# A two-stage attention and mixture-of-experts block: the schedule of its first sixteen steps and of its first routed tiles is rearranged

## The chip, the cores and the metric

The kernel runs on one core of a Trainium2 chip. The metric is the device time of one execution in microseconds (us), the median of three runs. A core has five engines that work at once and synchronize by semaphores: TensorE (PE in the profile; its weight loads are PEld), VectorE (DVE), ScalarE (ACT), GpSimd (POOL) and SyncE (SP), which here only issues DMAs. ACT and POOL issue DMAs too.

## What is computed

Four batches of 512 tokens with 512 features. Stage one is an attention whose softmax runs over the features; stage two sends every token to 2 of 8 experts.

```python
def _L0_xattn_ref(q, k, attn_mask, key_padding_mask, qc_score, Wq, bq, Wk, bk):
    qp = jnp.einsum('bsh,oh->bso', q, Wq) + bq
    kp = jnp.einsum('bth,oh->bto', k, Wk) + bk
    scores = jnp.einsum('bsh,bth->bst', qp, kp) * scaling
    scores = scores * qc_score
    scores = jnp.where(mask, -jnp.inf, scores)
    return jax.nn.softmax(scores, axis=-1)
...
x = x + jnp.tanh(g_xattn[0]) * _L0_xattn_ref(ctx_512, ctx_512, mask_SxS2_bk1, mask_BxS2_bf0, _layernorm(x, axis=-1), ...)
x = x + jnp.tanh(g_ffn[0]) * _L0_ffn_ref(_layernorm(x, axis=-1), ...)
```

`_L0_ffn_ref` takes sigmoid(x Wg), picks two experts per token, and adds w * W2(silu(W1 x) * W3 x) of both. Everything is fp32 in value: the kernel splits each weight and activation into a high and a low part and multiplies hi*hi, hi*lo and lo*hi.

## The kernel before

**Stage one** has 16 steps, one for each tile of 128 tokens. In step s, DVE forms the scores of tile s (`scores`, L664), their bias (`score_bias`, L675), its share of the weight splits (`split_lo`, L826), the layernorm statistics of a later tile (`first_stats`, L655) and the residual of tile s (`residual`, L687). ACT takes the exponential (L525), splits weights into their high parts (`split_hi`, L563), squares (L531), copies transposes (L540) and, every fourth step, the projected queries and keys (`project`, L520). POOL turns variances into reciprocal roots (`row_scales`, L395), centres the row of tile s-1 (`normed`, L410), does its share of the splits (L415) and, when a group of tiles has been routed, scatters one table entry per token and choice into `slot_table` in DRAM (`enter_slots`, L422; 32 scatters, 20 of them in stage one). PE forms scores and masks of the next tile, some idle matmuls (`spin`, L910), the transposes (L917), the projection (L888) and the router logits (L927). SP stores each finished row (`store_x1`, L318), waits until it has landed and loads the row of six tiles later into the same buffer (`reuse_x`, L314): `x_row` has a ring of six.

Weights come in 24 units. `SPLITS` says how many a step splits, `LO_BY_POOL` which low parts POOL makes, `LOADS` after which step a weight load is issued, `SCATTERS` and `LATE_SCATTERS` in which step or routed tile POOL issues which scatters.

**Stage two** walks a list of 39 routed tiles of 128 rows. SP reads the entries of a tile into `slot` (`load_slots`, L334). POOL gathers the rows (`gather`, L435). PE transposes them (`gathered`, L965), multiplies with W1 and W3 (`hidden`, L977 to L979), transposes the gated result (L989) and multiplies with W2 (`output`, L1004 to L1006). ACT copies the high part (L577), takes tanh (L585) and weights the result (`weighted_rows`, L598); DVE makes low parts (L805, L822) and the gate (L811, L814). POOL adds the rows into the output by an accumulating indirect DMA (`add_rows`, L454). The two result buffers `y` come free when the add two tiles earlier has landed. The list is made in two parts: the first 13 tiles from the first 10 tiles of tokens, the other 26 after the last group of six tiles has been routed (`router_ranks`, `router_weights`, `router_slots`, `list_tiles(1)` on DVE, `positions` on PE), whose 12 scatters stand in `LATE_SCATTERS`.

All orders are written by hand in one loop per engine; each engine does its list in that order.

## Time and profile before

| what | us |
|---|---|
| median of 3 runs (341.7 to 344.6) | 343.01 |
| profiled execution, its own time | 343.01 |
| span, first to last instruction | 341.2 |
| PE / PEld busy | 281.3 / 205.6 |
| DVE / POOL / ACT busy | 193.1 / 189.3 / 127.5 |

The span is one execution, told from its first to its last instruction; 1.8 us of the execution's time lie around it. Stage one takes the first 121 us, up to the first load of a routed tile's entries; PE starts the first routed tile at 130.75 us and the last at 325.94.

### The profile page before, as it was taken

Reading aid. Unit: us, or ns where it says so; the run is one execution under the profiler, and the core shown is the slowest. Engines: PE = TensorE matmul, PEld = TensorE weight load, DVE = VectorE, ACT = ScalarE, POOL = GpSimd, SP = SyncE. Lnnn points to the kernel's source line nnn. Section 1 sums busy time; section 2 is a strip of 40 time slices with the busy share of each in tenths; the row PEclk is TensorE's granted clock in tenths of the full one; section 3 lists DMA queues with packets and bytes.
Section 4 is the critical chain, followed back from the end, with each engine's and each line's share of the span. In section 5 each row is a group of like instructions: output and inputs, shape, how many; then the busy total and the mean of one; then the engine's idle time right before and its main releaser. Section 6 shows DMA issues by size and latency. Waiting matters only on the chain.

```text
span 341.2 us, 5162 instructions
## 1 busy us (share of the span) xinstructions
PE 281.3 (82%) x1311; PEld 205.6 (60%) x1316; DVE 193.1 (57%) x495; ACT 127.5 (37%) x239; POOL 189.3 (55%) x192
## 2 busy tenths in 40 slices
PE   3689985699637229679979999999999999999980
PEld 1134552344323227468857888888888888888860
DVE  3696969987999405963433454454545444454430
ACT  2677764447316514031321333223332333323320
POOL 4196987187744633176785554556545635654313
PEclk9989998569878557898997999999999999999997
DMA  7997988469995234244795666467666555865344
GB/s 225 318 404 283 306 316 270 142 161 158 204 205 133 61 97 121 62 61 66 68 107 89 113 122 117 77 119 128 121 101 119 107 108 78 158 104 102 55 62 61
DMA packets 27026, 48.69 MB, mean 143 GB/s; under 512 B 9524, under 2 KB 10296, under 8 KB 25976
## 3 DMA queue, kind: packets, MB, share of 16 engines
q0 software_dynamic: 9760, 20.49, 36.5%
q1 hardware_dynamic: 14408, 15.04, 14.8%
q10 hardware_dynamic: 2832, 12.85, 13.5%
q8 instruction: 13, 0.21, 0.3%
q14 instruction: 13, 0.11, 0.1%
HBM read 28.51 MB, written 19.85 MB: 142 GB/s over the span
## 4 chain that ended last, share of the span: by engine, by line
DMA 41%; issue 24%; POOL 12%; DVE 9%; PE 8%; POOLq 2%; ACT 1%; SPq 1%; ACTq 0%
DMA out<-rows,slot 28%; DMA out<-rows 8%; POOL rows L435 5%; POOL out L454 3%; POOL slot_table L422 3%; PE bank L888 2%; PE bank L910 2%; DMA rows<-in_x 1%; DMA rows<-xn_rows,slot 1%; DMA w_hi<-in_ctx_t 1%; PE bank L927 1%; POOLq L446 1%; DMA slot_table<-entry,slot_index 1%; DVE rows L687 1%; PE bank L895 1%
## 5 line engine op out<-in xcount | busy, mean ns | idle before, releaser
L454 POOL DMA_INDIRECT out<-rows,slot x39 | 62.0, 1590 | 71.8 <-DMA out<-rows,slot 36.8
L977 PE MATMUL bank<-w_hi,xt_hi 128*128 x156 | 66.3, 425 | 0.1
L805 DVE TENSOR_TENSOR xt_lo<-bank,xt_hi 128x512 fp32r<-128x512 f32 x39 | 27.0, 692 | 66.4 <-ACT xt_hi L577 66.4
L978 PE MATMUL bank<-w_lo,xt_hi 128*128 x156 | 62.3, 400 | 0.0
L979 PE MATMUL bank<-w_hi,xt_lo 128*128 x156 | 61.9, 397 | 0.0
L435 POOL DMA_INDIRECT rows<-xn_rows,slot x39 | 39.1, 1003 | 22.4 <-issue 16.7
L598 ACT ACTIVATE rows<-bank,slot 128x512 f32<-128x512 f32 x39 | 26.8, 687 | 53.9 <-PE bank L1006 44.4
L585 ACT ACTIVATE rows<-bank 128x256 f32<-128x256 f32 x39 | 15.0, 384 | 85.3 <-PE bank L979 85.3
L422 POOL DMA_INDIRECT slot_table<-entry,slot_index x32 | 33.1, 1034 | 20.0 <-issue 13.1
L811 DVE SCALAR_TENSOR_TENSOR rows<-rows,bank 128x256 f32<-128x256 f32 x39 | 16.4, 420 | 42.4 <-ACT rows L585 42.3
L1004 PE MATMUL bank<-w_hi,gt_hi 128*128 x78 | 31.4, 402 | 5.6 <-DVE gt_lo L822 5.6
L979 PEld LDWEIGHTS bank<-w_hi,xt_lo 128*128 128x128 f32 x156 | 30.2, 194 | 6.6
L977 PEld LDWEIGHTS bank<-w_hi,xt_hi 128*128 128x128 f32 x156 | 30.5, 195 | 5.5 <-issue 0.5
L978 PEld LDWEIGHTS bank<-w_lo,xt_hi 128*128 128x128 f32 x156 | 30.6, 196 | 5.0
L1006 PE MATMUL bank<-w_hi,gt_lo 128*128 x78 | 31.0, 397 | 0.0
L1005 PE MATMUL bank<-w_lo,gt_hi 128*128 x78 | 30.9, 396 | 0.0
L965 PE MATMUL bank<-ident,rows 128*128 128x128 f32 x156 | 24.9, 285 | 6.4 <-DMA rows<-xn_rows,slot 6.3
L965 PEld LDWEIGHTS bank<-ident,rows 128*128 128x128 f32 x156 | 20.0, 146 | 11.4 <-DMA rows<-xn_rows,slot 6.9
L927 PE MATMUL bank<-wg_sb,w_hi 128*128 128x8 f32 x120 | 17.4, 272 | 10.5 <-ACT w_hi L540 10.4
L927 PEld LDWEIGHTS bank<-wg_sb,w_hi 128*128 128x128 f32 x120 | 16.4, 210 | 15.6 <-ACT w_hi L540 14.7
L563 ACT CAST w_hi<-w_lo 128x1024 fp32r<-128x1024 f32 x24 | 24.3, 1037 | 3.8 <-PE bank L927 2.0
L577 ACT CAST xt_hi<-bank 128x512 fp32r<-128x512 f32 x39 | 22.5, 578 | 6.9 <-PE bank L965 6.9
(128 smaller groups left out, 447.9 us busy)
## 6 DMA issues: line engine op xcount, KB each, us to landing
w_lo<-in_w ACTq DMA_DIRECT2D x8, 1024.0 KB, 6.6
xn_rows<-w_hi SPq DMA_DIRECT2D x17, 256.0 KB, 5.7
rows<-in_x SPq DMA_DIRECT2D x16, 256.0 KB, 4.5
out<-rows SPq DMA_DIRECT2D x16, 256.0 KB, 6.4
w_lo<-in_w ACTq DMA_DIRECT2D x8, 512.0 KB, 12.1
w_hi<-in_ctx_t SPq DMA_DIRECT2D x4, 256.0 KB, 4.1
slot<-slot_table SPq DMA_DIRECT2D x39, 1.0 KB, 2.0
rows<-xn_rows,slot POOLq DMA_INDIRECT x39, 4.3
```

Source lines behind the costliest of these rows:

```text
L422: pool.indirect_dma_start(out=table[:, :], out_offset=bass.IndirectOffsetOnAxis(ap=slot_index[:, g % 2, t, c:c + 1], axis=0), in_=entry[:, ...
L435: pool.indirect_dma_start(out=xg[:, i % XG, :], out_offset=None, in_=xn_rows[0:SPARE + P * READY[segment(i)], :], in_offset=bass.IndirectO ...
L454: pool.indirect_dma_start(out=out[0:SPARE + P * READY[segment(i)], :], out_offset=bass.IndirectOffsetOnAxis(ap=slot[:, i, 0:1].bitcast(U32 ...
L805: dve.tensor_tensor(xt_lo[:, i % 2].rearrange("p k s -> p (k s)"), ps_x[i % 2][:], xt_hi[:, i % 2].rearrange("p k s -> p (k s)").bitcast(F32),
L927: mm = pe.matmul(ps_l[:, t * E:(t + 1) * E], normed_columns(tile)[:, k, :], wg_sb[:, k, :], start=(k == 0), stop=(k == KC - 1))
L965: mm = pe.transpose(ps_x[i % 2][:, k * P:(k + 1) * P], xg[:, i % XG, k * P:(k + 1) * P], ident[:])
L977: pe.matmul(ps_h[i % 2][:], xt_hi[:, i % 2, k, :], hi, start=(k == 0), stop=False)
L978: pe.matmul(ps_h[i % 2][:], xt_hi[:, i % 2, k, :], lo, start=False, stop=False)
L979: mm = pe.matmul(ps_h[i % 2][:], xt_lo[:, i % 2, k, :], hi, start=False, stop=(k == KC - 1))
L1004: pe.matmul(ps_o[i % 2][:], gt_hi[:, cols], hi, start=(c == 0), stop=False)
L1005: pe.matmul(ps_o[i % 2][:], gt_hi[:, cols], lo, start=False, stop=False)
L1006: mm = pe.matmul(ps_o[i % 2][:], gt_lo[:, cols], hi, start=False, stop=(c == FC - 1))
```

## The change

It rewrites the tables and moves pieces in every engine's list. Stage one: statistics are taken two tiles ahead instead of three, and POOL's reciprocal roots one tile ahead instead of two; ten splits on POOL instead of eight; three idle matmuls a step instead of five, behind the transposes and the projection instead of ahead of them; scatters start at step 8 instead of 9. The turn to stage two: SP loads the entries of all 13 first tiles before the last two stores of finished rows, where it loaded 4, stored one, loaded 9; the last tile's transposed columns lie in the buffer of tile 12 (which the third gather overwrites) instead of tile 14, so the third gather waits for the last router logits. Routed tiles: one order for all on PE, and the last router work spread over four tiles, its scatters from tile 2 to 6 instead of 1 to 7.

```diff
-    SPLITS = (1, 1, 2, 2, 1, 2, 1, 2, 1, 1, 1, 2, 1, 1, 1, 2)
-    LO_BY_POOL = (0, 1, 2, 4, 6, 7, 9, 10)
+    SPLITS = (1, 1, 2, 1, 2, 1, 2, 1, 2, 1, 2, 1, 1, 1, 1, 2)
+    LO_BY_POOL = (0, 1, 2, 4, 5, 7, 8, 10, 12, 14)
...
-    SCATTERS = {9: (0, 0, 3), 10: (0, 3, 6), 11: (0, 6, 9), 12: (0, 9, 12), 13: (1, 0, 4), 14: (1, 4, 8)}
-    LATE_SCATTERS = {1: (2, 0, 2), 2: (2, 2, 4), 3: (2, 4, 6), 4: (2, 6, 8), 5: (2, 8, 10), 6: (2, 10, 11), 7: (2, 11, 12)}
-    SPINS = 5
+    SCATTERS = {8: (0, 0, 3), 9: (0, 3, 6), 10: (0, 6, 9), 11: (0, 9, 12), 12: (1, 0, 2), 13: (1, 2, 5), 14: (1, 5, 8)}
+    LATE_SCATTERS = {2: (2, 0, 2), 3: (2, 2, 5), 4: (2, 5, 8), 5: (2, 8, 10), 6: (2, 10, 12)}
+    SPINS = 3
...
-            row = x_row(TILES - 2) if tile == TILES - 1 else early(12, 1)
+            row = x_row(TILES - 4) if tile == TILES - 1 else early(12, 1)
...
-                if step == TILES:
-                    for i in range(4):
-                        load_slots(i)
                 if 1 <= step <= TILES:
                     store_x1(step - 1)
...
                 if step == TILES - 1:
-                    listed(0)
-                elif step == TILES:
-                    for i in range(4, FIRST[1]):
-                        load_slots(i)
-            listed(1)
-            for i in range(FIRST[1], LIST):
-                load_slots(i)
+                    load_segment(0)
+            load_segment(1)
...
-                    pool.wait_ge(s_ve1, step + 3)
+                    pool.wait_ge(s_ve1, step + 2)
...
                     row_done(TILES - XR + i)
+                    if i == 2:
+                        pool.wait_ge(s_logits, TILES)
...
-            router_tanh(len(GROUPS) - 1)
             for i in range(LIST):
                 hidden_tanh(i)
                 if i > 0:
                     weighted_rows(i - 1)
+                else:
+                    router_tanh(len(GROUPS) - 1)
...
-                if step + 3 < TILES:
-                    first_stats(step + 3)
+                if step + 2 < TILES:
+                    first_stats(step + 2)
...
-            router_ranks(last)
             for i in range(LIST):
                 gate_rows(i)
                 if i + 2 < LIST:
                     gathered_lo(i + 2)
-                if i == 0:
-                    router_weights(last)
                 gated_transposed(i)
                 if i == 0:
+                    router_ranks(last)
+                elif i == 1:
+                    router_weights(last)
+                elif i == 2:
                     router_slots(last)
-                elif i == 1:
+                elif i == 3:
                     list_tiles(1)
...
                 if step % NT == 2 and step // NT + 1 < B:
                     project(step // NT + 1)
                     projected += 1
+                if step < TILES - 2:
+                    spin(projected)
...
                 if i == 0:
                     logits(TILES - 1)
-                    gathered(2)
-                elif i == 1:
-                    gate_transpose(0)
-                    positions(len(GROUPS) - 1)
-                    gathered(3)
-                    output(0, last)
-                    gate_transpose(1)
                 else:
                     output(i - 1, last)
-                    if i + 2 < LIST:
-                        gathered(i + 2)
-                    gate_transpose(i)
+                if i + 2 < LIST:
+                    gathered(i + 2)
+                if i == 1:
+                    positions(len(GROUPS) - 1)
+                gate_transpose(i)
```

PE in step 3 and 4 of stage one, before: scores and masks of the next tile (L895, L903, L904), then five idle matmuls (L910), then the transposes (L917), then the logits (L927).

```order
27 L927 MATMUL bank<-wg_sb,w_hi 128x8 x4
28 L895 MATMUL bank<-w_hi 128x512
29 L903 MATMUL bank<-w_hi,ident_bf 128x512
30 L904 MATMUL bank<-w_hi,ident_bf 128x512
31 L910 MATMUL bank<-w_hi,ident_bf 128x512 x5
32 L917 MATMUL bank<-ident,w_hi 128x128 x4
33 L927 MATMUL bank<-wg_sb,w_hi 128x8 x4
```

PE now, from the end of step 2 into step 3: transposes are L911, the projection L882, idle matmuls L904 with x3, logits L921, scores L889, masks L897 and L898.

```order
20 L911 MATMUL bank<-ident,w_hi 128x128 x4
21 L882 MATMUL bank<-w_hi 128x512 x2
22 L904 MATMUL bank<-w_hi,ident_bf 128x512 x3
23 L921 MATMUL bank<-wg_sb,w_hi 128x8 x4
24 L889 MATMUL bank<-w_hi 128x512
25 L897 MATMUL bank<-w_hi,ident_bf 128x512
26 L898 MATMUL bank<-w_hi,ident_bf 128x512
```

The transposes and the projection moved ahead of the idle matmuls.

POOL at the turn of the stages, before: two gathers, the last tile's root and centring (L389, L395, L410), then the third and further gathers.

```order
94 L435 DMA rows<-xn_rows,slot 128x512 [waits s_x1_out5,s_xn,s_slot_in1]
95 L389 TENSOR_SCALAR variances<-sqsum 128x1 [waits s_sq]
96 L395 TENSOR_TENSOR rstds<-variances,minus_half 128x1 [waits s_ve2]
97 L410 TENSOR_SCALAR rows<-rows,nmean,rstds 128x512 [waits s_rstd,s_x1_out1,s_xn]
98 L435 DMA rows<-xn_rows,slot 128x512 [waits s_x1_out0,s_xn,s_slot_in2]
99 L435 DMA rows<-xn_rows,slot 128x512 [waits s_x,s_slot_in3]
```

POOL there now:

```order
98 L431 DMA rows<-xn_rows,slot 128x512 [waits s_x1_out5,s_xn,s_slot_in1]
99 L383 TENSOR_SCALAR variances<-sqsum 128x1 [waits s_sq]
100 L389 TENSOR_TENSOR rstds<-variances,minus_half 128x1 [waits s_ve2]
101 L404 TENSOR_SCALAR rows<-rows,nmean,rstds 128x512 [waits s_rstd,s_x1_out1,s_xn]
102 L431 DMA rows<-xn_rows,slot 128x512 [waits s_x1_out0,s_logits,s_xn,s_slot_in2]
```

The order is the same, but the third gather has a new wait, `s_logits`, which PE raises for the last tile only after the whole first product of routed tile 0; PE's own list has the transposes of that gather ahead of everything of routed tile 1.

## Rows read from the trace of the kernel before

**Rows 1.** Busy time by stretch: PE, PEld, DVE, ACT, POOL, PE clock, DMA share, GB/s

```profile
188.00:332.00 144.00, 142.89 (x718) 119.19 (x717) 68.95 (x151) 46.51 (x90) 73.59 (x56) 1.00 0.62 106
62.00:75.00 13.00, 12.05 (x45) 5.98 (x46) 12.24 (x34) 5.90 (x11) 7.00 (x8) 0.51 0.48 143
```

**Rows 2.** Timeline of DVE in stage one: start, us, line, [idle before, releaser]

```profile
37.14 0.74 DVE L664 SCALAR_TENSOR_TENSOR w_hi<-rows,mv,bank 128x512 f32<-128x512 f32 x1
41.25 0.74 DVE L664 SCALAR_TENSOR_TENSOR w_hi<-rows,mv,bank 128x512 f32<-128x512 f32 x1
45.81 0.69 DVE L655 BATCH_NORM_STATS2 bn<-rows 128x6 f32<-128x512 f32 x1 [1.55 <-DMA rows<-in_x]
48.13 0.74 DVE L664 SCALAR_TENSOR_TENSOR w_hi<-rows,mv,bank 128x512 f32<-128x512 f32 x1
50.84 0.69 DVE L655 BATCH_NORM_STATS2 bn<-rows 128x6 f32<-128x512 f32 x1 [1.00 <-DMA rows<-in_x]
66.30 0.74 DVE L664 SCALAR_TENSOR_TENSOR w_hi<-rows,mv,bank 128x512 f32<-128x512 f32 x1
89.27 0.74 DVE L664 SCALAR_TENSOR_TENSOR w_hi<-rows,mv,bank 128x512 f32<-128x512 f32 x1
100.27 0.75 DVE L664 SCALAR_TENSOR_TENSOR w_hi<-rows,mv,bank 128x512 f32<-128x512 f32 x1
```

**Rows 3.** Timeline of DVE and of POOL, 56 to 60 us

```profile
56.70 2.40 DVE L730 SCALAR_TENSOR_TENSOR wts<-rank,sig 128x48 f32<-128x48 f32 x1
56.70 2.34 POOL L415 TENSOR_TENSOR w_lo<-w_lo,w_hi 128x1024 fp32r<-128x1024 f32 x1
```

**Rows 4.** Timeline of POOL: scatters of stage one

```profile
69.90 1.24 POOL L422 DMA_INDIRECT slot_table<-entry,slot_index  x1 [0.19 <-issue]
76.41 1.08 POOL L422 DMA_INDIRECT slot_table<-entry,slot_index  x1 [0.17 <-issue]
114.10 1.44 POOL L422 DMA_INDIRECT slot_table<-entry,slot_index  x1 [0.31 <-issue]
```

**Rows 5.** Timeline of PE and ACT in step 10: transposes, copy of the projected keys

```profile
79.29 0.60 PE L917 MATMUL bank<-ident,w_hi 128*128 128x128 f32 x4
81.64 0.69 ACT L520 ACTIVATE w_hi<-bank,bqk_sb 128x512 f32<-128x512 f32 x1 [0.17 <-PE bank L888]
```

**Rows 6.** Line L422, 114 to 115 us: the last scatter of stage one

```profile
DMA to landing us min/median/max: 5.8/5.8/5.8
```

**Rows 7.** Timeline of SP: loads of entries

```profile
121.42 4.13 SPq L334 DMA_DIRECT2D slot<-slot_table  x4
```

**Rows 8.** Timeline of PE and POOL, routed tiles 0 to 2

```profile
131.44 0.95 POOL L435 DMA_INDIRECT rows<-xn_rows,slot  x1 [0.69 <-PE bank L965]
134.52 0.95 PE L927 MATMUL bank<-wg_sb,rows 128*128 128x8 f32 x8
146.05 0.64 PE L977 MATMUL bank<-w_hi,xt_hi 128*128 x1
```

**Rows 9.** Line L435, 128 to 129 us: the third gather

```profile
DMA to landing us min/median/max: 3.5/3.5/3.5
```

**Rows 10.** Timeline of POOL: late scatters and adds of routed tiles

```profile
144.52 1.00 POOL L422 DMA_INDIRECT slot_table<-entry,slot_index  x1 [6.86 <-DVE slot_index L768]
161.33 1.61 POOL L454 DMA_INDIRECT out<-rows,slot  x1 [1.25 <-DMA out<-rows,slot]
167.12 1.60 POOL L454 DMA_INDIRECT out<-rows,slot  x1 [0.30 <-DMA out<-rows,slot]
```

**Rows 11.** Timeline of ACT: weighted rows of tiles 5 and 8

```profile
176.24 0.69 ACT L598 ACTIVATE rows<-bank,slot 128x512 f32<-128x512 f32 x1 [3.74 <-DMA out<-rows,slot]
192.66 0.69 ACT L598 ACTIVATE rows<-bank,slot 128x512 f32<-128x512 f32 x1 [0.98 <-PE bank L1006]
```

**Rows 12.** Line L454, 167 to 168 us: the add of routed tile 3

```profile
DMA to landing us min/median/max: 9.0/9.0/9.0
```

**Rows 13.** Line L454, 256 to 345 us: adds of late tiles

```profile
DMA to landing us min/median/max: 4.6/4.8/5.0
```

33 lines of the change are left out of this document (16 added, 17 removed).

## The prediction

> **What bounds the kernel now.** I read the busy times by stretch first. From 188 us on PE is busy 142.89 of 144 us at a granted clock of 1.00 [rows 1]: routed tiles 9 to 38 follow each other at what PE can do, and nothing in the change touches their work. From the weighted rows of tile 8 (192.66 [rows 11]) to the end of the span are 148.5 us that I take over unchanged. So the question is when the weighted rows of tile 8 come. Ahead of them lie stage one, up to the first load of a routed tile's entries at 121.42 (I call this moment X [rows 7]), and the start of the routed loop, 71.2 us from X to 192.66. In stage one the timeline of DVE shows what ends each step. In the routed loop the timelines of POOL and ACT count: ACT's weighted rows of tile 5 wait 3.74 us for an add to land [rows 11], PE stops behind them.
>
> **Stage one, part by part.** I write T9 for the start of step 9 on DVE and so on. Up to T6 = 41.25 I expect no shift: the waits there are for ACT's exponential behind the projection of step 2, whose queries and keys come a little earlier now, but three idle matmuls and the logits stand between them and the next scores.
>
> *Statistics two tiles ahead.* In steps 6 and 7 DVE waited 1.55 and 1.00 us for a row still on its way from DRAM [rows 2]. SP's ring of store, landing and load is unchanged, and each row is now wanted a step later, four us or more. Both waits go. Step 6 took 6.88 us (41.25 to 48.13); a step without wait or split takes 4.11 (37.14 to 41.25), so a split costs 6.88 - 1.55 - 4.11 = 1.22. Step 6 now has no split: it falls to 4.1, a gain of 2.8. Between T7 and T9 (18.2 us, 48.13 to 66.30) the 1.00 of waiting goes, one split moves from step 8 into step 7 (nothing in sum), and about 1.1 comes: step 7's exponential stands behind the projection of step 6, that behind the transposes, and these behind POOL's centred row, which was hidden by the wait for DRAM and is not any more. T9 comes at 63.6, 2.7 earlier.
>
> *Scatters from step 8, ten splits on POOL, roots one tile ahead.* This is what takes the gain back. Step 9's and 10's centred rows on POOL now stand behind three scatters each, and one split. POOL's first scatter starts 0.6 us after T9 (it started 3.6 after it, 69.90 against 66.30 [rows 2, 4]). One round of three scatters, root and centred row is 6.5 us (69.90 to 76.41 [rows 4]). A split by POOL is 2.4 [rows 3]. Two rounds and a split: 15.4, less the small gap behind the last, 15.1. So the centred row of tile 9 is ready at T9 + 15.7. PE's transposes and projection for the last batch take 2.4 from there (79.29 to 81.64 [rows 5]); from ACT's copy of the keys (81.64 [rows 5]) to T12 (89.27 [rows 2]) it is 7.6, router work and all. T12 = T9 + 15.7 + 2.4 + 7.6 = T9 + 25.7 where it was T9 + 23.0: 2.7 lost, T12 stays at 89.3. Roots one tile ahead bind in the same place: step 11's bias waits for POOL until T9 + 13.6, some 2 us late, which this longer chain covers. Step 12 loses one of two splits: T13 1.2 earlier.
>
> *The last scatters.* Before, the last one started at 114.10, 13.8 after T13 = 100.27 [rows 2, 4], as POOL had eight left for steps 13 and 14. Now six are left and POOL keeps pace: T13 + 5.2 (step 13, now with statistics) + 3.6 (squares, root, centred row) + 2.6 (two scatters ahead of the third) = T13 + 11.4, a gain of 2.4. It lands 5.8 later [rows 6]. SP then loads entries at once instead of behind the store of a centred row: 0.4. X comes 1.2 + 2.4 + 0.4 = 4.0 earlier, at about 117.5. I keep 0 to 7 for this: 7 if the centred row does not hold up steps 9 to 11, 0 if stores and scatters in flight hold POOL a step longer.
>
> *A rule against it.* While POOL made a low part (2.34 us), a DVE operation that reads two small tiles in SBUF began with it and took 2.40 [rows 3]. One of POOL's eight splits met such an operation; two more splits cost by this row at most 2 / 8 x 2.3 = 0.6, which I leave within the range. The Trainium skill (SBUF - State Buffer, "Who interferes with whom") says the two engines share one read interface as an exclusive lock, so by it each further split may cost up to its whole length, 4.7 for two.
>
> **The turn to the routed tiles.** The third gather now waits for the last logits. PE runs them behind the whole first product of tile 0 and starts them at 134.52, X + 13.1 [rows 7, 8]; they end at X + 14.1. POOL takes up a gather some 0.75 after PE's part (0.69 of waiting at 131.44 [rows 8]), and the rows land 3.5 later [rows 9]: X + 18.4. PE has the transposes of that gather next, ahead of tile 1, so it stands still for 4.2 us where it went straight on. SP is not worse: 13 entry loads at 1.03 each (4.13 for four [rows 7]) put the store of row 15 at X + 13.5, and ACT's first tanh waits for its landing until about X + 17, under the same stall. Against that, the two stalls of the old order in tile 1 (1.2 and 1.8) go. Adding up the products at the lower clock, tile 2 starts at X + 26.7, where it was 146.05, X + 24.6 [rows 7, 8]: 2.1 later.
>
> *Late scatters.* The last router work is spread over tiles 0 to 2, so the first of the 12 late scatters can start at X + 35.5 instead of X + 23.1 (144.52 [rows 10]). It stands ahead of the add of tile 1 on POOL, which waited for nothing of the kind. One tile with two scatters takes POOL 5.8 (161.33 to 167.12 [rows 10]); with three it takes 7.1. The adds of tiles 1 to 5 then start at X + 38.1, 45.2, 52.3, 58.1 and 63.9. An add landed 9.0 us after its start in this stretch [rows 12] and 4.8 later on [rows 13]. Weighted rows of tile 7 wait for the add of tile 5: X + 68.7 to 72.9, and PE's 4.8 a tile (718 matmuls in 144 us [rows 1], 24 to a tile) puts those of tile 8 at X + 74.5 to 77.6. They were at X + 71.2. The start of the loop is 3.3 to 6.4 longer; I take 5, as the packing of POOL's DMAs there is as dense as where 9.0 was measured.
>
> The second part of the list is not late: the last late scatter starts at X + 62, its entries are there by X + 71, and the gather of tile 13 is due only at X + 75.
>
> **The sum.** -4.0 + 5.0 = +1.0 on a span of 341.2 and, with the 1.8 around it, on the profiled execution's 343.01, which is also the median: 344.0, rounded. Stage one gains about what the first routed tiles lose.
>
> **The rivals.** *Gain kept (faster).* Adds land in 5 us, since the scatters come later but the gathers ahead of them are fewer, so the loop costs 3.3; and steps 9 to 11 are not held up by the centred row, so X comes 7 earlier. 343.0 + 3.3 - 7 = 339.3 or less. For it: DMA share was only 0.62 over the long stretch [rows 1], and the waits for rows are plainly removed. Against: POOL's list from 69.90 on has hardly a gap.
>
> *The clock (slower).* Two idle matmuls fewer in every step leave PE with more idle time. After its idle stretch in step 7 it ran 62 to 75 at 0.51, that is at 1.2 GHz instead of 2.4, busy 12.05 of 13 [rows 1]. At the lower level one step's PE work fills about 7 us even with three idle matmuls, against 4.1 to 5.1 that DVE needs. If two further steps fall to it, 2 us each: 348.0. It decides once PE's list is longer than DVE's. The Trainium skill (TensorE: Matmul & The Clock Gate, "Part 1: The HAM clock gate") has the low rate as the default that activity lifts; the trace agrees, with 0.51 there. For it speaks the count of idle matmuls, against it that they end up in the same gaps.
>
> *Scatters held back (slower).* Three scatters a tile on top of gather and add push landings past 9 us, and stage one gains less than 2: 343.0 + 6.4 - 1.5 = 347.9, up to 350 if the add of tile 5 lands 2 later still.
>
> **How the numbers follow.** One per cent, 3.4 us, is about what a measurement of this kernel can tell from no change: bounds 339.6 and 346.4. My forecast that the two halves cancel has 0.45; the gain kept 0.18; the clock 0.17; scatters held back 0.20. The range from 338.5 to 350.0 takes in the ends of both terms, -7 + 3.3 and -0.5 + 7, and leaves out about 0.1 on either side. Faster 0.18, same 0.45, slower 0.37.
>
> **What would show it.** The waits for rows from DRAM at DVE's statistics are gone; T9 is near 63.6 and T12 near 89; the first entry load is near 117.5; PE stands 4 us ahead of the third gather's transposes; POOL's first late scatter starts 35 us after the first entry load; ACT waits for adds in the weighted rows of tiles 3 to 7; tile 8's weighted rows come 76 us after the first entry load. I am wrong if PE's clock is low in more of stage one, if the scatters of stage one wait in POOL's queue, or if the loop from tile 9 on is not 4.8 a tile.

## The result: 2.5 per cent slower

The changed kernel took 350.79 us (median of 4 runs, 350.27 to 351.55), the kernel before 342.36 in runs on the same chip (341.0 to 344.6). The ratio is 1.0252, with a 95% interval of 1.0208 to 1.0297. The forecast of 344.0 was wrong: the time lies above the range, whose upper end was 350.0, and the change is a loss where no measurable difference was forecast.

In the profiled execution the span grew from 341.2 to 351.5, by 10.3 us. Where it came from can be read at the two cuts of the prediction:

| | before | forecast | after |
|---|---|---|---|
| X, first entry load | 121.42 | 117.5 (4.0 earlier) | 122.65 (1.2 later) |
| X to the weighted rows of tile 8 | 71.2 | 76.2 (5 more) | 80.0 (8.8 more) |
| from there to the end of the span | 148.5 | 148.5 | 148.9 |

The three differences, 1.2 + 8.8 + 0.3, are the 10.3 us. The last row of the table held: routed tiles 9 to 38 are what they were, and all of the error is in the first two, 5.2 and 3.8 us.

### Stage one in the profile after

The timeline of VectorE at the starts of steps 6, 7, 9, 11 and 12, and the wait ahead of step 11's normalisation (compare [rows 2]; columns as there):

```profile
40.65 0.74 DVE L658 SCALAR_TENSOR_TENSOR w_hi<-rows,mv,bank 128x512 f32<-128x512 f32 x1
44.65 0.74 DVE L658 SCALAR_TENSOR_TENSOR w_hi<-rows,mv,bank 128x512 f32<-128x512 f32 x1
...
63.04 0.74 DVE L658 SCALAR_TENSOR_TENSOR w_hi<-rows,mv,bank 128x512 f32<-128x512 f32 x1
...
75.72 0.73 DVE L658 SCALAR_TENSOR_TENSOR w_hi<-rows,mv,bank 128x512 f32<-128x512 f32 x1
...
85.56 0.16 DVE L677 RECIPROCAL rden<-prob_sum 128x1 f32<-128x1 f32 x1 [4.99 <-ACT bank L520]
...
92.22 0.74 DVE L658 SCALAR_TENSOR_TENSOR w_hi<-rows,mv,bank 128x512 f32<-128x512 f32 x1
```

Step 6 takes 4.0 us instead of 6.88, and the waits for rows from DRAM are gone. Step 9 starts at 63.04, 3.3 us earlier than before; the forecast was 63.6. Then the gain is lost in three steps: step 12 starts at 92.22, 2.9 us later than before. The 4.99 us at 85.56 is step 11 waiting for its exponential, and that stands behind the projection of the last batch. The chain that leads there runs over GpSimd and VectorE together (timeline, both engines, in order of time; compare [rows 3, 4]):

```profile
63.43 1.25 POOL L416 DMA_INDIRECT slot_table<-entry,slot_index  x1 [6.68 <-DVE slot_index L762]
64.68 1.21 DVE L820 TENSOR_TENSOR w_lo<-w_lo,w_hi 128x1024 fp32r<-128x1024 f32 x1
64.98 1.75 POOL L416 DMA_INDIRECT slot_table<-entry,slot_index  x1 [0.30 <-issue]
...
70.06 2.36 POOL L409 TENSOR_TENSOR w_lo<-w_lo,w_hi 128x1024 fp32r<-128x1024 f32 x1
70.33 3.16 DVE L820 TENSOR_TENSOR w_lo<-w_lo,w_hi 128x1024 fp32r<-128x1024 f32 x1
72.58 1.88 POOL L416 DMA_INDIRECT slot_table<-entry,slot_index  x1 [0.16 <-issue]
...
78.31 1.81 POOL L404 TENSOR_SCALAR w_hi<-rows,nmean,rstds 128x512 f32<-128x512 f32 x1 [0.20 <-POOL rstds L389]
78.35 1.22 DVE L820 TENSOR_TENSOR w_lo<-w_lo,w_hi 128x1024 fp32r<-128x1024 f32 x1
```

Read the durations in pairs. A scatter is 0.96 us when nothing is beside it and a centred row 0.77; beside a split on VectorE (L820) they take 1.75, 1.88 and 1.81. Between 60 and 122 us seven of GpSimd's operations (four scatters, two roots, one centred row) are stretched in this way, by 6.4 us in sum; before it was three, by 2.1 us. A split of VectorE takes 3.16 us beside one of GpSimd's. The centred row of tile 9 is done at 80.12, T9 + 17.1 instead of T9 + 15.7. The Trainium skill (SBUF — State Buffer, "Who interferes with whom") says that a VectorE instruction with two inputs in SBUF contends with a GpSimd instruction that reads SBUF; a split reads two tiles, and the centred row beside it agrees, 1.81 against 0.77.

What TensorE makes of the late row (its timeline; compare [rows 5]):

```profile
80.17 1.11 PE L911 MATMUL bank<-ident,w_hi 128*128 128x128 f32 x4 [4.18 <-POOL w_hi L404]
81.08 2.93 PE L882 MATMUL bank<-w_hi 128*128 128x512 f32 x4
```

TensorE stood for 4.18 us, its granted clock was 0.60 from 80.1 to 84.0 us (1.00 in the same work before), and the projection behind took 2.93 us where it took 1.88 before. And the end of stage one, last scatter and first entry load (compare [rows 4, 7]), with the two stretched scatters ahead:

```profile
103.55 2.07 POOL L416 DMA_INDIRECT slot_table<-entry,slot_index  x1 [0.28 <-issue]
...
112.86 1.79 POOL L416 DMA_INDIRECT slot_table<-entry,slot_index  x1 [0.31 <-issue]
114.96 0.96 POOL L416 DMA_INDIRECT slot_table<-entry,slot_index  x1 [0.30 <-issue]
```

```profile
122.65 13.97 SPq L334 DMA_DIRECT2D slot<-slot_table  x13
```

### The turn and the loop in the profile after

The third gather, the stall of TensorE for it, and the first product of tile 2 (timelines of GpSimd and TensorE; compare [rows 8, 9]):

```profile
137.52 1.08 POOL L431 DMA_INDIRECT rows<-xn_rows,slot  x1 [8.05 <-PE bank L921]
141.68 1.12 PE L959 MATMUL bank<-ident,rows 128*128 128x128 f32 x4 [4.95 <-DMA rows<-xn_rows,slot]
...
149.17 0.49 PE L971 MATMUL bank<-w_hi,xt_hi 128*128 x1
```

Gather at X + 14.9 (forecast 14.85), stall 4.95 (4.2), tile 2 at X + 26.5 (26.7). Then the first late scatter and the adds of tiles 1, 2 and 4 (timeline of GpSimd; compare [rows 10]):

```profile
157.56 1.00 POOL L416 DMA_INDIRECT slot_table<-entry,slot_index  x1 [4.72 <-DVE slot_index L762]
160.16 1.61 POOL L450 DMA_INDIRECT out<-rows,slot  x1 [0.30 <-issue]
...
167.55 1.60 POOL L450 DMA_INDIRECT out<-rows,slot  x1 [0.64 <-ACT rows L591]
...
180.39 1.61 POOL L450 DMA_INDIRECT out<-rows,slot  x1 [0.30 <-issue]
```

X + 34.9 for the scatter (forecast 35.5), X + 37.5, 44.9 and 57.7 for these adds (38.1, 45.2, 58.1): the issue times are right to 0.6 us. Not so the landings. ScalarE's weighted rows (timeline) wait for them:

```profile
177.15 0.69 ACT L591 ACTIVATE rows<-bank,slot 128x512 f32<-128x512 f32 x1 [8.44 <-DMA out<-rows,slot]
184.48 0.69 ACT L591 ACTIVATE rows<-bank,slot 128x512 f32<-128x512 f32 x1 [5.89 <-DMA out<-rows,slot]
191.73 0.69 ACT L591 ACTIVATE rows<-bank,slot 128x512 f32<-128x512 f32 x1 [3.65 <-DMA out<-rows,slot]
...
202.64 0.69 ACT L591 ACTIVATE rows<-bank,slot 128x512 f32<-128x512 f32 x1 [0.99 <-PE bank L1001]
```

Before, tile 5 waited 3.74 us [rows 11], and tile 6 waited longer, for the add of tile 4:

```profile
183.40 0.69 ACT L598 ACTIVATE rows<-bank,slot 128x512 f32<-128x512 f32 x1 [5.71 <-DMA out<-rows,slot]
```

From issue to landing the adds of tiles 1 to 5 now took 6.6, 9.5, 9.8, 11.3 and 7.8 us. The forecast used 9.0, the add of tile 3 before [rows 12]. The add of tile 4 before was issued at 172.91 and released the weighted rows at 183.40, so it took about 10.4: 11.3 is little more than that. All seven adds between 160 and 200 us (the group by line), then the one of tile 4:

```profile
L450 POOL DMA_INDIRECT out<-rows,slot x7: 1596/1605/1612, 160.2 to 198.5; - x7
...
DMA to landing us min/median/max: 4.9/7.8/11.3
```

```profile
DMA to landing us min/median/max: 11.3/11.3/11.3
```

TensorE stood 5.25 us for the rows behind such a wait, and then ran at a lower granted clock, 0.50 from 180.0 to 185.4 us. The stretches show it (columns: window, its length, busy us of each engine, granted clock, DMA share, GB/s; compare [rows 1]):

```profile
62.00:75.00 13.00, 12.64 (x42) 7.21 (x41) 11.95 (x30) 7.59 (x14) 10.07 (x9) 0.58 0.44 120
...
202.64:346.00 143.36, 140.06 (x700) 116.05 (x698) 66.61 (x146) 45.76 (x88) 73.74 (x56) 1.00 0.60 102
```

```profile
172.65:182.65 10.00, 4.75 (x15) 3.40 (x15) 2.19 (x5) 1.45 (x3) 7.86 (x8) 0.81 0.92 70
182.65:192.65 10.00, 9.80 (x43) 7.92 (x41) 2.29 (x5) 2.47 (x5) 5.21 (x5) 0.85 0.91 119
```

In the two stretches from 172.65 on the DMA engines are busy 0.92 and 0.91 of the time while they move only 70 and 119 GB/s; later they are busy 0.60 for 102. The kernel before had such a stretch too, with its adds and two scatters a tile:

```profile
171.42:181.42 10.00, 7.79 (x38) 6.26 (x38) 3.04 (x7) 1.83 (x4) 7.96 (x7) 0.96 0.98 103
```

So a high share does not by itself tell the long loop from the short one. Nor do more packets fill the engines, as the counts say (10 us of the changed kernel, then the 143.36 us after 202.64):

```profile
DMA packets 391, 0.70 MB, mean 70 GB/s; under 512 B 137, under 2 KB 137, under 8 KB 390
```

```profile
DMA packets 9202, 14.67 MB, mean 102 GB/s; under 512 B 3777, under 2 KB 3777, under 8 KB 9190
```

The later stretch has about 640 packets in 10 us, and more small ones. By share and count (390 packets at 91.6%, 6303 at 58.4% of 16 engines) a packet of the queue that GpSimd feeds takes 0.38 us in the first stretch and 0.21 in the later one. Why packets last longer there is not shown.

### The profile page after: what moved, and what is told of

The parts are those of the page before. It is cut to its first block, busy times and chain, and to the rows that moved or that the text cites. A ratio compares the mean times of both kernels' runs of the same rounds, so it can differ in the third digit from the quotient of the medians.

```text
span 351.5 us, 5188 instructions
## 1 busy us (share of the span) xinstructions
PE 289.7 (82%) x1324; PEld 210.3 (60%) x1330; DVE 193.0 (55%) x493; ACT 128.2 (36%) x239; POOL 197.7 (56%) x193
## 4 chain that ended last, share of the span: by engine, by line
DMA 28%; issue 25%; POOL 17%; PE 15%; DVE 10%; POOLq 2%; ACT 2%; SPq 0%; ACTq 0%; DVEq 0%
DMA out<-rows,slot 23%; POOL slot_table L416 5%; POOL rows L431 5%; POOL out L450 3%; PE bank L882 3%; DMA rows<-xn_rows,slot 2%; PE bank L889 2%; PE bank L904 2%; PE bank L921 2%; DVE rows L681 1%; POOLq L442 1%; DMA w_hi<-in_ctx_t 1%; PE bank L911 1%; PE bank L959 1%; POOL rstds L389 1%
## 5 line engine op out<-in xcount | busy, mean ns | idle before, releaser
L973 PE MATMUL bank<-w_hi,xt_lo 128*128 x156 | 62.3, 399 | 0.0
L431 POOL DMA_INDIRECT rows<-xn_rows,slot x39 | 40.0, 1025 | 27.0 <-issue 16.8
L416 POOL DMA_INDIRECT slot_table<-entry,slot_index x32 | 35.4, 1105 | 24.3 <-DVE slot_index L762 16.0
L591 ACT ACTIVATE rows<-bank,slot 128x512 f32<-128x512 f32 x39 | 26.8, 687 | 60.8 <-PE bank L1001 38.1
L959 PE MATMUL bank<-ident,rows 128*128 128x128 f32 x156 | 25.7, 291 | 11.3 <-DMA rows<-xn_rows,slot 11.3
L959 PEld LDWEIGHTS bank<-ident,rows 128*128 128x128 f32 x156 | 20.9, 150 | 16.5 <-DMA rows<-xn_rows,slot 11.5
L904 PE MATMUL bank<-w_hi,ident_bf 128*128 128x512 bf16 x81 | 26.9, 449 | 2.9 <-ACT w_hi L515 2.6
L409 POOL TENSOR_TENSOR w_lo<-w_lo,w_hi 128x1024 fp32r<-128x1024 f32 x10 | 23.7, 2368 | 0.0
```

The source lines that it names most:

```text
L416: pool.indirect_dma_start(out=table[:, :], out_offset=bass.IndirectOffsetOnAxis(ap=slot_index[:, g % 2, t, c:c + 1], axis=0), in_=entry[:, ...
L431: pool.indirect_dma_start(out=xg[:, i % XG, :], out_offset=None, in_=xn_rows[0:SPARE + P * READY[segment(i)], :], in_offset=bass.IndirectO ...
L904: pe.matmul(ps_q[:], ident_bf[:], attn_neg[:, 0, :], start=True, stop=True)
L959: mm = pe.transpose(ps_x[i % 2][:, k * P:(k + 1) * P], xg[:, i % XG, k * P:(k + 1) * P], ident[:])
L973: mm = pe.matmul(ps_h[i % 2][:], xt_lo[:, i % 2, k, :], hi, start=False, stop=(k == KC - 1))
```

## The experiments

Two questions stood after the result. Why did a step 9 that came 3.3 us earlier end in a first entry load that came 1.2 us later? And what of the loop's 8.8 us belongs to which part of the change? I call the start of the entry loads X and the weighted rows of tile 8 W8. Each kernel was profiled once; ratios are to runs of the kernel before on the same chip in the same session. Runs of one kernel spread more in these sessions (341 to 353 us for the kernel before) than in the first comparison, so the steps in the profile say more than a ratio near one. The changed kernel itself was not run again in them, and the kernel before had medians of 346.7 to 348.2 us there, against 342.36 in the first comparison. So what an edit saves can't be read off by subtracting its ratio from 1.0252.

### The halves of the change

**Stage one alone**: the kernel before with the tables, the statistics, roots and idle products of the changed stage one. The table of weight loads, `LOADS`, is part of the change too: two loads come a step later and one a step earlier.

```diff
-    SPLITS, LO_BY_POOL, LOADS, SCATTERS, SPINS   (of before)
+    SPLITS, LO_BY_POOL, LOADS, SCATTERS, SPINS   (of the change)
...
-                if step + 3 < TILES:
-                    first_stats(step + 3)
+                if step + 2 < TILES:
+                    first_stats(step + 2)
...
```

> The kernel before with only the changed stage one (tables, statistics and roots one tile closer, three idle matmuls behind the transposes). Theory (the loss is made in the routed loop): the first entry load comes within 1.5 us of where it came before, the loop is as before, ratio 1.000 to 1.007. Rival (stage one is the cause, through TensorE's lower clock and GpSimd's crowded list, and also delays the loop): ratio 1.015 or more.

Measured: ratio 0.9996 (0.9953 to 1.0039). Steps 9 and 12 at 62.94 and 92.30, X at 121.69, W8 at X + 72.5. The changed stage one gives nothing and costs nothing that can be measured; its gain at step 9 is lost by step 12 as in the changed kernel.

**Turn and loop alone**: the changed kernel with stage one of before (the diff above, turned round).

> The changed kernel with the stage one of before: only the turn and the routed loop are changed. Theory: first entry load to the weighted rows of tile 8 takes 80 us instead of 71.2, so ratio 1.022 to 1.028. Rival (stage one is the cause): ratio under 1.010.

Measured: ratio 1.0281 (1.0188 to 1.0375), W8 at X + 78.0. The whole loss sits in the turn and the loop, whose 78.0 us compare with 70.5 to 74.0 in the twelve profiles that have turn and loop of before. X came at 128.5 with a stage one that is that of before, which showed that X moves between executions by more than I had taken; the kernel before was therefore profiled again:

> The kernel before itself, as a measure of what two equal kernels show. Ratio 0.996 to 1.004. If the first entry load comes at 121.4 again, give or take 1, the forecast's base was sound and the changed stage one, at 121.6 to 124.0 in seven profiles, gains nothing; if it comes at 123 to 125, the profile of before was an early one and up to 2 us of the missed 5.2 are its luck.

Measured: ratio 0.9943 (0.9892 to 0.9994) for two equal kernels, so 0.6% is no difference here. X came at 123.89, W8 at X + 70.7. The stage one of before thus has X at 121.42, 123.89 and 128.50 in three profiles, the changed one at 121.64 to 125.88 in eight, median 122.6. The base of my forecast was an early one, and X in one profile can't show a gain of 2 us.

### What holds stage one

**Five idle products instead of three** in the changed stage one.

```diff
-    SPINS = 3
+    SPINS = 5
```

> The kernel before with the changed stage one, but with five idle products a step instead of three (still behind the transposes). The changed stage one alone left the time as it was (0.9996), with step 9 on VectorE three us earlier and step 12 three us later. Theory A (what took the gain back is GpSimd's longer list in steps 8 to 11, each of its operations stretched beside VectorE's): idle products do nothing about it, step 12 stays at 92, the first entry load at 121.5, ratio 0.998 to 1.004. Rival B (the low granted clock of TensorE between 80 and 95 us takes it back): with five the clock is up there, the projection at 81 takes 1.9 instead of 2.9 us, step 12 comes at 90, the first entry load at 119.5, ratio 0.993 to 0.996.

Measured: ratio 1.0004 (0.9967 to 1.0041), step 12 at 93.5, 29.7 after step 9, X at 123.45. The rival falls as a remedy: the clock did not rise (stretch of step 10 to 12; the granted clock is the column ahead of the last two):

```profile
75.00:95.00 20.00, 17.68 (x50) 8.79 (x51) 10.92 (x35) 6.90 (x13) 16.43 (x19) 0.56 0.75 164
```

What a high clock would bring can be read from the eight profiles of the changed stage one with three idle products. Their granted clock in this stretch runs from 0.50 to 0.88, and from step 9 to step 12 they take 29.9 us at 0.50 and 29.2 at 0.88: 0.7 us at most, not the 6 that were lost.

**First scatters one step later** (the whole table of scatters of before), and **eight low parts on GpSimd instead of ten** (with the table of splits of before as well), each in the changed stage one.

```diff
-    SCATTERS = {8: (0, 0, 3), 9: (0, 3, 6), ...
+    SCATTERS = {9: (0, 0, 3), 10: (0, 3, 6), ...
```

```diff
-    SPLITS = (1, 1, 2, 1, 2, 1, 2, 1, 2, 1, 2, 1, 1, 1, 1, 2)
-    LO_BY_POOL = (0, 1, 2, 4, 5, 7, 8, 10, 12, 14)
+    SPLITS = (1, 1, 2, 2, 1, 2, 1, 2, 1, 1, 1, 2, 1, 1, 1, 2)
+    LO_BY_POOL = (0, 1, 2, 4, 6, 7, 9, 10)
```

> The kernel before with the changed stage one, but with the table of scatters of before: the first three in step 9 instead of step 8, eight left for steps 13 and 14. Theory A (GpSimd's list is what holds step 12): the centred row of tile 9 stands behind three scatters fewer on GpSimd, step 12 comes 3 us earlier, at 89; at the end eight scatters stand where six stood, which costs 2 to 3: first entry load at 121 to 122, ratio 0.998 to 1.003, but with the steps shifted against one another. Rival B (clock): step 12 stays at 91 to 92 and the end gets longer: first entry load at 124, ratio 1.006.

> The kernel before with the changed stage one, but with eight low parts on GpSimd instead of ten, in the steps where they stood before. Theory A (GpSimd's list and the stretching by the shared read port): two operations of 2.3 us leave GpSimd, step 12 comes 2 us earlier (90), VectorE has two splits of 1.2 us more; first entry load at 120.5 to 121.5, ratio 0.996 to 1.000. Rival B (clock): unchanged step 12 at 92 and 1 to 2 us more on VectorE: first entry load 122.5, ratio 1.003.

Measured: ratios 1.0005 (0.9957 to 1.0054) and 0.9968 (0.9918 to 1.0019). From step 9 to step 12 it is 25.2 and 24.2 us instead of 29.4, so GpSimd's list is what held step 12: shorten it and 4 to 5 us return, at a clock that stayed where it was (stage one alone, then eight low parts; 0.76 with the scatters one step later too):

```profile
75.00:95.00 20.00, 13.45 (x55) 6.01 (x53) 12.27 (x34) 6.93 (x15) 16.15 (x18) 0.76 0.79 203
```

```profile
75.00:95.00 20.00, 16.36 (x66) 7.80 (x65) 16.07 (x45) 9.10 (x17) 12.73 (x16) 0.76 0.97 155
```

But X is at 123.61 and 121.17, not earlier. **Statistics alone** (the second half of the first diff, with the tables of before) shows the same:

> The kernel before with one edit: statistics and roots two tiles and one tile ahead, so that no row from DRAM is waited for. Tables and idle products are those of before. Theory A: step 9 comes 1.5 to 2.5 us earlier (64.5), GpSimd's list is as short as before and starts earlier, so most of it lasts: step 12 at 87.5, first entry load at 119.5 to 120, ratio 0.994 to 0.997. Rival C (the wait for rows was covered anyway, something else such as landings of the scatters sets the end of stage one): step 9 earlier, first entry load where it was, 121.4, ratio 0.999 to 1.001.

Measured: ratio 1.0052 (1.0003 to 1.01), step 13 at 96.4, 3.8 us earlier than before, and X at 122.66. In none of the three does a gain at step 12 or 13 show at X or in the ratio, beyond what equal kernels differ by. GpSimd's timelines say where it ends. Scatters one step later:

```profile
97.79 0.96 POOL L422 DMA_INDIRECT slot_table<-entry,slot_index  x1 [0.30 <-issue]
105.60 0.97 POOL L422 DMA_INDIRECT slot_table<-entry,slot_index  x1 [6.84 <-issue]
```

Eight low parts, then statistics alone:

```profile
103.57 0.77 POOL L410 TENSOR_SCALAR w_hi<-rows,nmean,rstds 128x512 f32<-128x512 f32 x1 [3.73 <-DMA xn_rows<-w_hi]
```

```profile
101.03 0.77 POOL L410 TENSOR_SCALAR w_hi<-rows,nmean,rstds 128x512 f32<-128x512 f32 x1 [6.79 <-DMA xn_rows<-w_hi]
```

GpSimd stands 4 to 7 us, either ahead of a centred row, for the store of an earlier one to land, or between two scatters with no wait written between them. In the kernel before the second kind is 4.74 us at 105.89 and in its repetition 4.54 at 107.41; each ends 0.6 us after the scatter of 91.48 or 93.19 landed (105.3 and 106.8), which took 13.8 and 13.6 us. With the scatters one step later the stand of 6.84 us ends 0.7 us after the scatter of 93.12 landed. The loads of the weights, 512 KB each and six of them issued in steps 10 to 12, are in flight then. So I spread these loads.

**Weight loads spread**, in four stage ones: that of before, the changed one, statistics alone, eight low parts.

```diff
-    LOADS = {..., 9: (9,), 10: (10, 11), 11: (12, 13), 12: (14, 15)}
+    LOADS = {0: (2,), 1: (3,), ..., 9: (11,), 10: (12, 13), 11: (14,), 12: (15,)}
```

> The kernel before with one edit: the weight loads of 512 KB are issued one a step from step 0 on (two in step 10), instead of one a step with gaps and two in each of steps 10 to 12. Theory T (traffic: scatters issued at 82 to 91 us land 10 to 14 us later and GpSimd stands 4.7 us before the third scatter of the second group): those landings fall to 6 to 9 us, the stand of 4.7 us goes, the first entry load comes 2 to 4 us earlier than 121.4, unless the rows of x, which share the queue's engines, come later in steps 3 to 8; ratio 0.990 to 0.997. Rival A (GpSimd's own list): first entry load at 121 to 122, ratio 0.998 to 1.002.

> The kernel before with the changed stage one (alone it took 0.9996) and the same spread of the weight loads. In it GpSimd never waited for a store or a scatter after step 9. Theory A (its end is set by GpSimd's list, the centred row of tile 9 coming at 80): first entry load at 121 to 122, ratio 0.998 to 1.003. Theory T (traffic) would have it at 119, ratio 0.993.

> The kernel before with statistics two tiles ahead (alone 1.005: step 13 at 96.4, then a centred row that waited 6.8 us for a store to land) and the spread of the weight loads. Theory T (traffic): that wait goes or falls below 2 us, the eight last scatters start at 97 to 98 and the first entry load comes at 117 to 119, ratio 0.986 to 0.994. Rival A: first entry load at 121 to 122, ratio 0.999 to 1.003.

> The changed stage one with eight low parts on GpSimd (alone 0.997: step 12 at 88.6, a centred row waiting 3.7 us for a store to land, first entry load 121.2), the rest as before, and the spread of the weight loads. Theory T: the 3.7 us go, first entry load at 118, ratio 0.986 to 0.992, the fastest of all. Rival A: first entry load at 121, ratio 0.997.

Measured: ratios 0.9955 (0.9912 to 0.9998), 1.0095 (1.0045 to 1.0144), 0.992 (0.987 to 0.997) and 0.9997 (0.9952 to 1.0042); X at 120.87, 125.83, 122.96 and 120.81. With the loads spread, GpSimd's stand between two scatters in the kernel before falls from 4.74 to 1.69 us:

```profile
101.10 0.96 POOL L422 DMA_INDIRECT slot_table<-entry,slot_index  x1 [0.30 <-issue]
103.74 0.97 POOL L422 DMA_INDIRECT slot_table<-entry,slot_index  x1 [1.69 <-issue]
```

and with eight low parts the wait of 3.73 us for a store is gone. With statistics alone a centred row still waits 6.20 us for a store, in a repetition (below) it does not. (The profiled execution with the 6.20, at 345.76 us, was one of the longer ones of its kernel, the shortest being 340.46.) So traffic is the likely cause of the stands, and which of them shows changes between executions. The time hardly follows. In the kernel before X was to come 2 to 4 us earlier and came 0.5 earlier than in its first profile, 3.0 earlier than in its second. VectorE waits longer for rows of x, 2.97 and 2.28 us in steps 5 and 7, where it was 1.55 and 1.00 in steps 6 and 7: the likely reason is that the loads now meet those. In the changed stage one, where GpSimd waited for no landing, the ratio is 1% up, which is more than equal kernels showed, and X is the latest but two of all. The only ratio under 0.995 was repeated:

> Statistics two tiles ahead and weight loads spread, in the kernel before, a second time (0.992 with an interval of 0.987 to 0.997 the first time). Theory T (traffic) expects 0.990 to 0.996 again and a first entry load at 119 to 121. If it was chance among runs that spread over 10 us: 0.998 to 1.002.

Measured: 0.9905 (0.9865 to 0.9944), X at 119.84. It is the best version that I ran, twice below 1; but equal kernels showed 0.9943 in the same session, and the intervals overlap. A gain over the kernel before of about half a per cent is possible and not shown.

### What makes the loop long

**Third gather free**: the last tile's transposed columns go into another row, so the gather needs no wait for the logits (ScalarE's first weighted rows wait for them in its place).

```diff
-            row = x_row(TILES - 4) if tile == TILES - 1 else early(12, 1)
+            row = x_row(TILES - 2) if tile == TILES - 1 else early(12, 1)
...
-                    if i == 2:
-                        pool.wait_ge(s_logits, TILES)
...
```

> The changed kernel with the last tile's columns again in the buffer of tile 14, so that the third gather doesn't wait for the last logits. Theory: the store of the last row stands behind 13 entry loads and holds the first tanh until 17 us after the first entry load, so PE's stall of 5 us only shrinks by 1.5; the time falls by 1 to 2 us. Rival (the gather's wait alone makes the stall): it falls by 4 to 5 us.

**SyncE's order of before** in the changed kernel.

```diff
+                if step == TILES:
+                    for i in range(4):
+                        load_slots(i)
                 if 1 <= step <= TILES:
                     store_x1(step - 1)
...
+                elif step == TILES:
+                    for i in range(4, FIRST[1]):
+                        load_slots(i)
...
```

> The changed kernel with one edit undone: SyncE loads four entries, stores row 14 and then loads nine more, instead of thirteen loads ahead of the stores. Theory A (the third gather's wait for the logits sets the turn, the stores lie under it): first tanh comes earlier, tile 2 still starts 26.5 us after the first entry load, ratio 1.022 to 1.026, as the changed kernel. Rival B (the stores behind thirteen loads hold the split of unit 23 and the first tanh, and so everything in the turn): tile 2 at 24.5, ratio 1.015 to 1.019.

Measured: ratios 1.0157 (1.0104 to 1.021) and 1.0151 (1.0004 to 1.0299). Tile 2 starts at X + 26.5 and X + 26.1, as in the changed kernel (26.5). With the gather free, ScalarE's last split waits 6.58 us for the store behind the thirteen entry loads, and TensorE stands 5.92 us for what follows from it; with SyncE's order restored, the gather's wait remains. Either alone keeps the turn where it is; the two waits were not taken away together. W8 came at X + 79.0 and X + 78.2, like the other profiles of the changed loop (80.0 and 78.0), so the lower ratios are no gain that the steps show.

**The router work and the late scatters as before** in the changed kernel; then **the router work alone** as before, with the changed table of scatters.

```diff
-    LATE_SCATTERS = {2: (2, 0, 2), 3: (2, 2, 5), 4: (2, 5, 8), 5: (2, 8, 10), 6: (2, 10, 12)}
+    LATE_SCATTERS = {1: (2, 0, 2), 2: (2, 2, 4), 3: (2, 4, 6), 4: (2, 6, 8), 5: (2, 8, 10), 6: (2, 10, 11), 7: (2, 11, 12)}
...
+            router_ranks(last)
             for i in range(LIST):
                 gate_rows(i)
                 if i + 2 < LIST:
                     gathered_lo(i + 2)
+                if i == 0:
+                    router_weights(last)
...
```

> The changed kernel with the last router work ahead of and in routed tiles 0 and 1 again, and the late scatters two a tile from tile 1 on as before. Theory (scatters that start late and stand three a tile ahead of the adds make the loop long): the first late scatter starts about 25 us after the first entry load instead of 35, and the time falls by 4 to 7 us. Rival (adds land late because GpSimd's DMAs are dense there whatever their order): it falls by less than 2 us.

> The changed kernel with the last group's router work done as before, ahead of the loop, but with the changed table of late scatters (from tile 2: 2, 3, 3, 2, 2). With both undone the ratio was 1.006. Theory A (the router work stands ahead of the scatters and so of the add of tile 1; once it is early the packing of three a tile costs little): add of tile 1 at 31 us after the first entry load, the weighted rows of tile 8 at 76 to 77, ratio 1.005 to 1.010. Rival B (the three scatters a tile are what holds the adds up): adds of tiles 3 to 5 land in 9 to 11 us, the weighted rows of tile 8 at 79, ratio 1.015 to 1.02.

Measured: 1.0064 (1.0021 to 1.0108) with W8 at X + 76.5, and 1.0115 (0.9996 to 1.0234) with W8 at X + 79.0. Router work early is worth little by itself: with it the adds of tiles 2 to 4 still land 9.1 to 11.0 us after their start. The table of scatters brings another 2.5 us. Together they undo 3.5 of the loop's 8.8 us. Of the other 5.3 a part stands in the turn: TensorE waits 5.43 us for the third gather, as in the changed kernel (4.95), and 3.16 us more for a gate that stands behind the early router work on VectorE, and the first weighted rows come at X + 29.2 (25.4 in the changed kernel, 24.6 before).

**The scatters spread**: 1, 2, 2, 2, 2, 2, 1 in tiles 2 to 8, and **two a tile** in tiles 2 to 7, router work late in both.

```diff
-    LATE_SCATTERS = {2: (2, 0, 2), 3: (2, 2, 5), 4: (2, 5, 8), 5: (2, 8, 10), 6: (2, 10, 12)}
+    LATE_SCATTERS = {2: (2, 0, 1), 3: (2, 1, 3), 4: (2, 3, 5), 5: (2, 5, 7), 6: (2, 7, 9), 7: (2, 9, 11), 8: (2, 11, 12)}
```

```diff
+    LATE_SCATTERS = {2: (2, 0, 2), 3: (2, 2, 4), 4: (2, 4, 6), 5: (2, 6, 8), 6: (2, 8, 10), 7: (2, 10, 12)}
```

> The changed kernel, but with its twelve late scatters spread over tiles 2 to 8 (1, 2, 2, 2, 2, 2, 1) instead of tiles 2 to 6 (2, 3, 3, 2, 2). The changed kernel took 1.025 of before; its adds of tiles 2 to 5 landed 9.5 to 11.3 us after their start. Theory A (three scatters beside a gather and an add in one tile hold the adds up): with two a tile the adds land in 7 to 9 us, the weighted rows of tile 8 come 78 us after the first entry load instead of 80, ratio 1.018 to 1.021. Rival B (it is only that the add starts late behind the router work): the adds of tiles 3 to 5 start 1 to 3 us earlier and the rest as it was, 79.5 us, ratio 1.023. Rival C (later last scatters make the entries of the second part late): tile 8 at 81 us or a new wait of the gather of tile 13, ratio 1.028.

> The changed kernel with its twelve late scatters two a tile in tiles 2 to 7 (instead of 2, 3, 3, 2, 2 in tiles 2 to 6). Packing theory: the adds of tiles 3 to 5 start 1 to 2.5 us earlier and land in 6 to 9 us instead of 9.5 to 11.3; weighted rows of tile 8 at 73 to 76 us after the first entry load instead of 80, and without the wait that the spread over tiles 2 to 8 brought at tile 10; ratio 1.005 to 1.010, against 1.025 of the changed kernel. Rival (the first scatter's lateness alone sets the adds): tile 8 at 79, ratio 1.02.

Measured: 1.0101 (1.0052 to 1.015) with W8 at X + 73.0, and 1.0167 (1.0133 to 1.0202) with W8 at X + 79.4. With the spread the adds land in 4.9 to 7.0 us, and W8 comes 7 us earlier than in the changed kernel, outside the 78.0 to 80.0 of the four profiles of the changed loop in which only the stage one or the turn differed; 3.7 of the 7 are lost again at tile 10, where the gather of tile 13 now waits for its entries, as a later last scatter makes them late:

```profile
203.90 1.01 POOL L431 DMA_INDIRECT rows<-xn_rows,slot  x1 [4.54 <-DMA slot<-slot_table]
```

Two a tile was to do as well without that wait, and did not: the adds landed up to 11.0 us later. The share of the DMA engines differs between the two (stretches from X + 50 and X + 60 on with the spread, then from X + 60 on with two a tile, where the ten us before had 0.73):

```profile
174.01:184.01 10.00, 6.87 (x31) 4.85 (x31) 4.35 (x10) 1.93 (x4) 7.87 (x8) 1.00 0.79 71
184.01:194.01 10.00, 9.23 (x47) 7.19 (x45) 3.62 (x8) 2.71 (x5) 7.97 (x7) 1.00 0.71 95
```

```profile
185.88:195.88 10.00, 6.70 (x24) 4.98 (x24) 2.77 (x6) 2.94 (x6) 7.86 (x8) 0.83 1.06 102
```

GpSimd is busy the same in both, 7.9 us of ten. With one scatter less at the start the share stays at 0.79 and landings stay short; with two it reaches 1.06 and they get longer. Why such a small difference tips it is open. One profile of each is all there is, and the kernel before had landings like those of two a tile: 9.7 us in its repetition and 10.9 with stage one alone changed.

The add of tile 4, which the weighted rows of tile 6 wait for, puts the runs side by side (us after X, but for the landing, which counts from the start of the add):

| | add of tile 4 starts | lands after | weighted rows of tile 6 | W8 |
|---|---|---|---|---|
| before | 51.5 | 10.4 | 62.0 | 71.2 |
| before again | 51.7 | 9.7 | 61.4 | 70.7 |
| changed kernel | 57.7 | 11.3 | 69.1 | 80.0 |
| router work and scatters as before | 57.4 | 9.8 | 67.2 | 76.5 |
| scatters spread | 55.3 | 7.0 | 62.3 | 73.0 |
| two scatters a tile | 58.1 | 10.1 | 68.2 | 79.4 |

Of the 7.1 us by which the weighted rows of tile 6 are later than before, 6.2 are the later start of the add, which was forecast, and 0.9 is the longer landing. The spread gains by both, 2.4 us by the start and 4.3 by the landing.

## Why the prediction was wrong

**Right**: the waits for rows gone and T9 (63.6, measured 63.04); the turn (third gather X + 14.85, 14.9; tile 2 X + 26.7, 26.5); the first late scatter (X + 35.5, 34.9) and the adds' starts, to 0.6 us; that ScalarE waits for adds in tiles 3 to 6 (in tile 7, which the forecast had too, it waited for TensorE); 148.5 us from tile 8's rows to the end (148.9); the second part of the list not late.

**The term "X comes 4.0 earlier"** was mis-sized by 5.2 us. Its parts, measured minus forecast: T9 -0.6; the centred row of tile 9 +1.4 (17.1 for 15.7), as GpSimd's operations were stretched beside splits; from there to the copy of the keys +1.5 (3.9 for 2.4), the transposes and the projection at a granted clock of 0.60 after the stand of 4.18; from there to T12 +0.6; T12 to T13 -0.2; T13 to the last scatter +1.7 (13.1 for 11.4), stretched scatters again; to the entry load +0.8. I had weighed the stretching under "A rule against it" and priced it for the two further splits on GpSimd alone, 0.6 us. It met scatters, roots and a centred row as well, 6.4 us in sum for 2.1, since the order of the list and not the number of splits decides what stands beside a split. Five idle products left the low clock and the time where they were, eight low parts brought 5 us back between step 9 and step 12 at an unchanged clock: GpSimd's list is the cause there, by experiment; the size of the stretching is read from rows and was not varied by itself.

Two things no step of mine had. The profile of before was an early one: the same kernel again had X 2.5 us later, so about that much of the 5.2 may not be the change's. And a gain at step 12 can end where GpSimd stands for landings around 100 us, as three profiles showed. My wording "0 if stores and scatters in flight hold POOL a step longer" named it as an end of the range; with X as measured, 1.2 later and so outside my 0 to 7, it should have been the likely case.

**The term "the loop costs 5"** was mis-sized by 3.8 us. The issue times were right, the landing was not: I used 9.0 us as the ceiling, from one add of before, and "the packing of POOL's DMAs there is as dense as where 9.0 was measured" was the step that failed. The very next add of the same trace had taken about 10.4 us, and its wait of 5.71 us stood in ScalarE's timeline. The changed kernel's took 11.3 and put the rows of tile 6 at X + 69.1, where 58.1 + 9.0 gives 67.1; a stand of TensorE for 2.10 us and a granted clock of 0.83 behind it put those of tile 8 at X + 80.0 where 77.6 was my end. The sum has a slip besides: 68.7 and 4.8 make 73.5 and not 74.5, so the lower end of the term was 2.3 and not 3.3; the middle would then have been lower still. I held the late start of the adds for part of the price only, 5 of up to 6.4: it alone is 6.2 us at the add of tile 4.

The rival "scatters held back" names landings past 9 us, and they came; its price of 347.9 to 350 fell short by 0.8 us since it still gave stage one a gain of 1.5. That three scatters a tile are what pushes them there is not shown: two a tile landed in 9.7 to 10.9 us in the loop of before and in 11.0 in the last run. Spreading the scatters, with nothing else changed, took W8 from X + 80.0 to 73.0; by what mechanism the landings got short is open. With stage one of before the same loop gave W8 at X + 78.0, so some 2 us of the 8.8 may move between executions.

Of the 2.5% the halves account so: stage one none (0.9996), turn and loop all of it (1.028). With router order and scatters undone the ratio is 1.0064, about what equal kernels differ by, though 5.3 of the loop's 8.8 us are still in that profile. The two don't fit together exactly, and the first comparison may have caught the kernel before on its fast side: its profile had X early, and its median was 4 to 6 us below those of the later sessions. How much of the 2.5% would stand in those was not measured.

## What to carry to other kernels

Price an engine's list with its operations as they are beside the neighbour's (0.77 us alone, 1.81 beside a split), and follow an early gain to the last wait of the stage: here three gains at step 12 ended at a landing. Where a stretch is held by landings, read all of them and not one: the add behind the one that I took was 1.4 us slower. When an add starts later, everything that waits for its landing moves by as much. And profile the kernel before twice before a forecast rests on a moment in it: here two executions differed by 2.5 us at the cut.

## What was not expected of the hardware

In the stretch where scatters, gathers and adds alternate, the DMA engines' share is 0.91 to 1.06 at 70 to 119 GB/s in the kernel before, the changed one and the run with two a tile (0.79 and 0.71 with the scatters spread), and 0.60 at 102 GB/s in the long stretch of the changed kernel, though that has more packets. By the packets that the profile counts, scatters without gathers and adds take almost nothing of it: five of them from 63.4 to 75 us in the changed kernel, with the software queue (the one that GpSimd feeds) at

```profile
q0 software_dynamic: 96, 0.00, 0.7%
```

GpSimd stood for 4.74, 4.54 and 6.84 us between two indirect DMAs of one loop without a wait between them, and went on 0.6 to 0.7 us after an earlier one had landed. More idle products did not raise TensorE's granted clock: 0.56 between 75 and 95 us with five; with three it was 0.50 to 0.88 in eight profiles of the same stage one.
